# A graph network's third spline convolution: one copy of the moving operand instead of two

### What is the reference?

```
pos    = pseudo * 4;  i0 = clip(floor(pos), 0, 3);  frac = pos - i0      # 3 dimensions, 5 knots each
basis  = product over the 3 dimensions of frac or 1 - frac               # 8 corners of 125 knots
z      = einsum('ni,kio->nko', x, W)                                     # x: [N, 32], W: [125, 32, 32]
msg    = sum over the 8 corners of basis * z[col, knot]
out[i] = mean over the edges of node i of msg, + b
```

### What does the change do?

`outer_products` gives the product the 64 columns of `apart` once, where it gave them twice by a broadcast dimension, and `keep` reads the same 256 columns of each PSUM bank as before through a simpler pattern. `REP` goes. Weights, number of matmuls, waits and all other work stay.

```diff
@@ third_conv
-    REP = P // (2 * F)
@@ keep (ScalarE)
                 for r in range(4):
                     last = act.activation(by_round[:, half, r, rnd],
-                                          pa[0:K3, r, 0:TR * P].rearrange("p (e f i) -> p e f i", e=REP, f=F)[:, 0],
+                                          pa[0:K3, r, 0:TR * 2 * F].rearrange("p (f i) -> p f i", f=F),
                                           ACT.Copy)
@@ outer_products (TensorE)
-                        last = pe.matmul(pa[0:K3, r, 0:TR * P].rearrange("p (e f j s) -> p e f j s", e=REP, j=TR, s=2)[:, :, :, j, :],
-                                         basis[at, q // HALF, q % HALF, :],
-                                         apart[at, q // HALF, q % HALF, :, :].unsqueeze(1)
-                                         .to_broadcast([32, REP, F, 2]),
+                        last = pe.matmul(pa[0:K3, r, 0:TR * 2 * F].rearrange("p (f j s) -> p f j s", j=TR, s=2)[:, :, j, :],
+                                         basis[at, q // HALF, q % HALF, :], apart[at, q // HALF, q % HALF, :, :],
                                          start=True, stop=True)
```

### Where does the old version spend its time?

How to read it: one execution, slowest core, us unless ns; L and a number is a source line. 1 busy time by engine, 2 the same in 40 slices (tenths; PEclk the granted TensorE clock), 3 DMA queues, 4 the chain that set the end, 5 groups by cost and what they waited for, 6 DMA issues and landing times. The chain is left out here.

```text
span 11362.1 us, 410865 instructions
## 1 busy us (share of the span) xinstructions
PE 8337.0 (73%) x149059; PEld 7472.3 (66%) x149060; DVE 7961.9 (70%) x18151; ACT 4365.5 (38%) x11249; POOL 6874.9 (61%) x6842
## 2 busy tenths in 40 slices
PE   6666666666574556656679968898997788888888
PEld 6665555555463555555568847777776677887886
DVE  5577777777574444444458848888887688888887
ACT  0000000000353333333346634444444566666664
POOL 0277777777334777777777717777776244443343
PEclk9999999999999787778789979999999788777787
DMA  1033333332102333333332212222221344444433
GB/s 39 16 74 67 67 67 66 66 67 63 25 9 59 113 111 111 112 111 111 111 108 76 76 34 62 62 61 62 62 63 53 108 127 129 128 126 128 127 129 95
DMA packets 825176, 932.53 MB, mean 82 GB/s; under 512 B 336619, under 2 KB 581923, under 8 KB 824589
## 3 DMA queue, kind: packets, MB, share of 16 engines
q1 hardware_dynamic: 641290, 726.84, 22.6%
q0 software_dynamic: 183808, 204.63, 6.8%
HBM read 610.68 MB, written 134.61 MB: 66 GB/s over the span
## 5 line engine op out<-in xcount | busy, mean ns | idle before, releaser
L765 POOL DMA_INDIRECT edges_by_rank<-rank_stage,rank_idx x1568 | 1841.3, 1174 | 504.5 <-issue 477.3
L1427 POOL DMA_INDIRECT c_near_ranked<-h_rows,c_idx x1568 | 1667.6, 1063 | 477.7 <-issue 477.7
L1552 ACT ACTIVATE c_products<-c_pa 125x512 f32<-125x512 f32 x2368 | 1222.8, 602 | 1795.9 <-PE c_pa L1596 1786.5
L1879 POOL DMA_INDIRECT edges_b<-c_send_rows,c_send_idx x1184 | 1307.5, 1104 | 396.0 <-issue 351.8
L1596 PE MATMUL c_pa<-c_near_apart,c_basis 32*125 32x128 f32 x18944 | 743.7, 294 | 1015.5 <-DVE c_near_apart L1515 913.7
L289 PE MATMUL acc_s<-hot_col,hot_row 128*123 128x78 f16 x3136 | 757.0, 410 | 975.4 <-ACT start_table L721 860.0
L2527 PE MATMUL acc_mi_mo<-msg,hot_e 128*128 128x32 bf16 x11328 | 1379.3, 190 | 122.9 <-DVE hot_e L2406 111.2
L289 PEld LDWEIGHTS acc_s<-hot_col,hot_row 128*123 128x123 f16 x3136 | 718.8, 320 | 1010.1 <-issue 873.4
L1596 PEld LDWEIGHTS c_pa<-c_near_apart,c_basis 32*125 32x125 f32 x18944 | 636.8, 194 | 1134.4 <-issue 1134.4
L2527 PE MATMUL acc_mi_mo<-msg_rest,hot_e 128*128 128x32 bf16 x11328 | 1354.5, 181 | 0.0
L2527 PE MATMUL acc_mi_mo<-msg_low,hot_e 128*128 128x32 bf16 x11328 | 1353.7, 181 | 0.0
(11 more groups left out here) (402 smaller groups left out, 21025.2 us busy)
## 6 DMA issues: line engine op xcount, KB each, us to landing
own_d<-hparts SPq DMA_DIRECT2D x1888, 96.0 KB
rows<-local_rows SPq DMA_DIRECT2D x472, 256.0 KB, 3.9
hi_rows_in<-hi_rows SPq DMA_DIRECT2D x392, 256.0 KB
c_dst_rows_in<-dst_rows SPq DMA_DIRECT2D x148, 512.0 KB
near_by_rank<-c_near_ranked SPq DMA_DIRECT2D x98, 768.0 KB
rows_both<-hi_rows SPq DMA_DIRECT2D x196, 196.0 KB
near_h<-c_near_h SPq DMA_DIRECT2D x74, 512.0 KB
c_near<-near_h SPq DMA_DIRECT2D x148, 256.0 KB
```

What stands on the lines that cost most here:

```text
L765: pool.indirect_dma_start(g.ranked, bass.IndirectOffsetOnAxis(idx[:, r, q:q + 1], 0), stage[:, r, q, :], None, bounds_check=last_rank, oob ...
L1427: pool.indirect_dma_start(near[:, b, q, :], None, g.h1_rows, bass.IndirectOffsetOnAxis(idx[:, b, q:q + 1], 0), bounds_check=last_node, oob ...
L1552: last = act.activation(by_round[:, half, r, rnd], pa[0:K3, r, 0:TR * P].rearrange("p (f e) -> p f e", f=width), ACT.Copy)
L1879: pool.indirect_dma_start(g.edges_b, bass.IndirectOffsetOnAxis(sending.idx[:, n, q:q + 1], 0), sending.rows[:, n, q, :], None, bounds_chec ...
```

### What were the times without the change?

| what | before |
|---|---|
| time, median of 3 runs | 11,360.75 us |
| the profiled execution | 11,363.9 us |
| its span | 11,362.1 us |
| TensorE busy | 8,337.0 us (73%) |
| VectorE busy | 7,961.9 us (70%) |
| GpSimd busy | 6,874.9 us (61%) |
| ScalarE busy | 4,365.5 us (38%) |
| outer products of conv 3 (L2121), first and last start | 6,823.1 and 8,760.8 us |
| records of L2121 (each f32 matmul leaves two) | 18,944 |
| one record of L2121: min, median, max | 267, 268, 573 ns |

### What did the forecast say?

The VectorE-TensorE loop was taken to set conv 3's period; one burst's saving of 0.1 us over 148 chunks gave 15 us off 11,360.75 us, so 11,345 us, range 11,305 to 11,385.

### Did it help?

The edit hardly moved the run time (+0.28%).

The change made the kernel slower: 11,393.37 us median against 11,360.75 us (13 runs each), a ratio of 1.0028 with a 95% interval of 1.0020 to 1.0037. I had predicted 11,345 us, inside 11,305 to 11,385.

A forecast was written before the change was run, and what follows sets the result against it.

The forecast's parts named there:

- the burst: In conv 3, 32 records of 32x125 weights, four times a chunk: 1.08 us to between 1.08 and 0.80, likely about 1.0.
- the weight load alone: Four 128x128 f32 records with 32 columns take 140 ns each, about what a strip's record costs in conv 3's bursts.
- one burst of four: In each conv 3 chunk, only the second burst's saving lies on the period-setting loop: 148 x 0.1 = 15 us.
- a fall of the clock: In conv 3, a fifth less clock adds some 2 us a chunk, giving about 11,650 us; chance of slower 0.14.
- the term for the clock: Conv 3's granted clock, 1.00 before; its possible fall stood as a slower case of about 11,650 us, outside the 15 us saving.
- the saving alone: Over conv 3's 148 chunks, 0.1 us each gives 15 us, at most 148 x 0.28 = 41 us.
- A later stage: Stage of narrow 32-column products after conv 3, clock 0.77 at 88% busy, cited as the sign that conv 3's clock could fall.

### Why was the prediction wrong?

**The main cause.** The second copy of the moving operand cost almost nothing and kept TensorE's clock up. Without it the granted clock of conv 3 (7,260 to 8,460 us) fell from 1.00 to 0.97, in 15 stretches at 1.2 GHz inside the loop, 102 us in all, and one over its end; inside the loop the kernel before had none. The kernel took 11,393.37 us after 11,360.75, where 11,345 had been forecast. That it is the streamed columns was shown by runs. With the second copy in two of four bursts the clock was 1.00 and the time that of the kernel before (ratio 1.0001, 0.9992 to 1.0010). With 32 columns, which leaves out half of each product, it was 0.86 and the ratio 1.0152. With 64 columns and 18 added products of 78 columns before TensorE's longest wait it was 1.00 and the ratio 0.9995. With the same 18 products only 8 columns wide it was 0.97 and the ratio 1.0016: 22.9 us more for the width of the added products alone, TensorE being 94% busy both times.

**Right: the burst is hardly set by its columns.** The forecast read, from four f32 records with 128-column weights at 140 ns each, that the weight load alone is about the price of a record of a burst, and put the burst at 1.0 us after 1.08. It took 1.03 us with 64 columns, and 1.00 us with 32. At 32 columns that is 125 ns a record on each row strip (1.00 us for 8 records). The weight loads of the bursts and of the 128x128 f32 weights, as recorded in the kernel before (min/median/max in ns):

```profile
L2121 PEld LDWEIGHTS c_pa<-c_near_apart,c_basis x18944: 178/183/331, 6823.1 to 8760.7; 32*125 32x125 f32 x200
L2150 PEld LDWEIGHTS c_small<-c_group_out,c_node_hot x592: 186/190/192, 6854.1 to 8766.9; 128*128 128x128 f32 x198
```

The Trainium skill, page "TensorE: Matmul & The Clock Gate", section "LDWEIGHTS (loading the stationary operand)", says that the load goes by the number of weight columns and not of rows, as columns over 1.2; as an estimate from that page, 104 ns for 125 columns. The trace agrees in kind: 32 rows with 125 columns took 183 ns, nearly as long as 128 rows with 128 columns (190 ns). It does not agree with the figure: 183 ns is well above 104 ns, and so is the 125 ns from one record to the next on a strip.

**Right, but small: what reaches the period.** The forecast was that one burst of four lies on the loop between VectorE and TensorE, so 0.1 us a chunk, 15 us in all. A period is the time from one chunk's spread of the shifts to the next one's. The last 144 periods took 1,890.7 us in the kernel before, 13.13 us each. In the changed kernel the 112 periods that lie clear of the half-clock stretches took 13.08 us each. That is 0.05 us a period, as much as one burst got shorter, and about 8 us in all.

**Wrong: the clock was taken as a side risk.** The forecast named a fall of the clock as the strongest way to a slower kernel, put slower at 14%, and priced it as a fall by a fifth through the whole stage (+2 us a chunk, 11,650 us). The clock did fall, but for short times: the mean went down by 3%. The 144 periods took 1,905.7 us, 14.9 us more than before. Against the 8 us that the narrow bursts give, the 15 stretches cost about 23 us, some 1.5 us each for 6.8 us at half clock. In 6.8 us at half clock TensorE gets 3.4 us behind; that its waits, about 1.3 us a chunk, absorb the rest is an argument and was not tested. The end of the stage adds to it: from the last spread to the last outer product 28.1 us after 22.9. Together with 1.1 us more at the start that is the 21.3 us of the two profiled executions. The median of the timed runs moved by 32.6 us; how many stretches those runs had is not known, so the rest of it stays open.

**The step that failed** is the term for the clock. The sum was the saving alone, 15 us, and counted the clock at nothing. No number stood behind that zero: 1.00 at 90% busy had been measured with 128 columns only. The fall stood beside the sum as an event that either stays away or holds for the whole stage, and the range ended at 11,385 us with nothing for a fall in between. The runs showed what lies between. Of 1,880 us in the loop 102 us ran at half clock, which cost about 23 us in the profiled execution against 8 us saved, and the end of the stage 5 us more. With 18 added products of 78 columns the clock stayed at 1.00, and the ratio was 0.9995.

The forecast had the hint in hand. A later stage was as busy (88%), had narrower products and ran at 0.77. That pair alone could show nothing, since the later stage also streams bf16 where the bursts are f32, and a part of its products is 96 columns wide and not 32. A busy share does not tell how much is streamed: the burst takes 1.00 us with 32 columns and 1.08 us with 128.

The Trainium skill, page "TensorE: Matmul & The Clock Gate", sections "HAM oscillation — how this bites in real kernels" and "A second HAM failure mode: psum-queue depth-cycling", explains falls of the clock by TensorE's idle time between groups of products. By that reading, filling the idle time with 8-column products should have held the clock about as well as 78-column ones do. It was 0.97 with 8 columns and 1.00 with 78, so the measurement decides for streamed columns here.

**Not settled.** In the changed kernel all 15 falls came 1.1 to 2.4 us after the end of a wait of TensorE of 0.9 to 1.4 us, for the tile from which it spreads the coordinate shifts (own_wide, made by VectorE). Waits as long passed without a fall in the same kernel. In the kernel with the 8-column products 11 of the 14 distances from one fall to the next are 105.8 us, about 8 chunks. What, beside the streamed columns, picks the chunks was not tried, nor whether the chip counts columns or something that goes with them, such as the time in which the array multiplies. The shorter full clock at the end of the stage is not explained by the bursts' width alone: with the second copy in two of four bursts the way from the last spread to the last outer product was still 27.2 us, on the other chip.

### What carries over to other kernels?

Before narrowing what TensorE streams, ask two things of the profile: whether weight loads already set the distance between its records (then there is little to gain), and whether the stage's granted clock is at 1.00 with the width that it has. Columns that stream beside a weight load can be nearly free (here 64 of them cost 0.05 us a burst) and can be what holds 2.4 GHz. A mean clock of 0.97 over hundreds of microseconds was here 15 stretches at half clock, which only windows of a few microseconds showed. An equal busy share is no sign that nothing changed, since a slower clock makes TensorE busier. If the copy is to go, the same hold can be had from a few wide products in a place where TensorE waits anyway. Here that was worth no more than the copy itself (0.9995, interval 0.9986 to 1.0004).

### What did the runs show of the hardware?

- TensorE can be 94% busy by the profile and still fall to 1.2 GHz: with 18 added products of 8 columns a chunk the clock over 1,200 us was 0.97, with 18 of 78 columns 1.00, at busy times of 1,123.67 and 1,122.25 us (at full clock alone, 93.3% and 93.6% busy). The kernel with 8 columns never waited longer than 1.0 us between 6,860 and 8,740 us.
- On four row strips, a burst of 32 f32 records with 125-column weights takes 1.08, 1.03 and 1.00 us for 128, 64 and 32 streamed columns at full clock, and 1.89 us for 64 at half.
- Half-clock time in 1,880 us of the loop: none with two bursts of 128 and two of 64 columns a chunk, 102 us with four of 64, 583 us with four of 32. Each fall was to half and back to full, in stretches from 3.4 us.
- An f32 weight load of 125 columns and 32 rows is recorded with 183 ns, one of 128 columns and 128 rows with 190 ns.
